# One list of transfers in due order, and the first products of a step by rows of 128

**Trace summary.** One profiled execution on the slowest core, in us unless ns is written; L12 is line 12 of the kernel. 1 busy time (PEld: TensorE's weight loads), 2 busy tenths in 40 slices (PEclk: granted clock), 3 DMA queues, 4 the chain that ended last, 5 costly groups with the idle time before them and its releaser, 6 DMA issues.

```text
span 1005.8 us, 8584 instructions
## 1 busy us (share of the span) xinstructions
PE 896.7 (89%) x2640; PEld 481.3 (48%) x2640; DVE 735.9 (73%) x1073; ACT 355.6 (35%) x488; POOL 45.9 (5%) x40
## 2 busy tenths in 40 slices
PE   0077898897997999999999989899999999999995
PEld 0033343443443444444445455565656566767552
DVE  2554685876866778676796798787987988976586
ACT  3234134223132412313043424343252434633354
POOL 0000000000000000000000000000000000000122
PEclk9998898998998999999999989999999999999998
DMA  9999999999999999999999979797989697969582
GB/s 368 420 422 422 420 420 422 418 419 420 418 421 421 420 421 420 419 394 391 409 338 423 418 311 383 291 359 291 409 291 387 238 381 289 379 242 424 195 333 84
DMA packets 58076, 370.77 MB, mean 369 GB/s; under 512 B 6448, under 2 KB 6576, under 8 KB 17328
## 3 DMA queue, kind: packets, MB, share of 16 engines
q1 hardware_dynamic: 43056, 287.39, 71.2%
q10 hardware_dynamic: 14976, 82.84, 20.4%
HBM read 366.02 MB, written 4.19 MB: 368 GB/s over the span
## 4 chain that ended last, share of the span: by engine, by line
PE 41%; DMA 4%; DVE 3%; issue 2%; ACT 1%; DVEq 0%; ACTq 0%; POOL 0%
PE resident L726 12%; PE prod L726 11%; DMA stream<-adj_t 4%; PE prod L740 4%; PE prod L742 4%; PE prod L744 4%; PE resident L742 1%; PE resident L740 1%; PE resident L744 1%; DVE pair_sum L803 1%; PE prod L698 1%; PE resident L716 1%; PE prod L704 1%; DVE stream_lo L850 0%; DVE out_acc L832 0%
## 5 line engine op out<-in xcount | busy, mean ns | idle before, releaser
L726 PE MATMUL prod<-stream,scaled 128*128 128x512 f32 x656 | 301.5, 609 | 19.6 <-DMA stream<-adj_t 18.5
L613 ACT ACTIVATE natural<-natural 128x2048 f32<-128x2048 f32 (+2 forms) x104 | 156.0, 1500 | 367.0 <-DMA natural<-adj_n 232.6
L726 PE MATMUL resident<-stream,scaled 128*128 128x512 f32 x536 | 244.7, 604 | 15.1 <-DMA stream<-adj_t 15.1
L726 PEld LDWEIGHTS prod<-stream,scaled 128*128 128x128 f32 x656 | 126.6, 196 | 174.5 <-issue 167.0
L803 DVE TENSOR_TENSOR pair_sum<-stream 128x1024 f32<-128x1024 f32 x126 | 153.9, 1221 | 65.2 <-DMA stream<-adj_t 61.8
L640 ACT ACTIVATE hi<-stream 128x1024 fp32r<-128x1024 f32 x112 | 114.9, 1056 | 181.4 <-DMA stream<-adj_t 114.1
L726 PEld LDWEIGHTS resident<-stream,scaled 128*128 128x128 f32 x536 | 101.5, 193 | 135.1 <-issue 113.4
L850 DVE TENSOR_TENSOR stream_lo<-stream,hi 128x1024 fp32r<-128x1024 f32 x112 | 133.0, 1218 | 26.5 <-ACT hi L640 26.4
L832 DVE TENSOR_TENSOR out_acc<-prod,out_acc 128x512 f32<-128x512 f32 x140 | 95.8, 687 | 64.4 <-PE prod L726 52.7
L811 DVE TENSOR_TENSOR quad_sum<-pair_sum 128x512 f32<-128x512 f32 x161 | 111.5, 692 | 18.0 <-DVE row_acc_mid L783 0.9
L740 PE MATMUL prod<-hi,s_hi 128*128 128x512 f32 x208 | 91.7, 441 | 7.7 <-DVE out_acc L832 5.1
(11 more groups left out here) (53 smaller groups left out, 554.8 us busy)
## 6 DMA issues: line engine op xcount, KB each, us to landing
stream<-adj_t SPq DMA_DIRECT2D x211, 1024.0 KB, 11.5
natural<-adj_n ACTq DMA_DIRECT2D x52, 1024.0 KB, 9.9
cache<-adj_t SPq DMA_DIRECT2D x51, 1024.0 KB, 13.8
natural<-adj_n ACTq DMA_DIRECT2D x28, 768.0 KB, 8.9
natural<-adj_n ACTq DMA_DIRECT2D x24, 256.0 KB, 7.3
xt<-x_t SPq DMA_DIRECT2D x16, 256.0 KB, 10.7
cache<-x_n SPq DMA_DIRECT2D x4, 1024.0 KB, 9.2
out<-cache SPq DMA_DIRECT2D x16, 256.0 KB, 3.5
```

Of the source, the lines that this page charges most:

```text
L613: nc.scalar.activation(piece, piece, ACT.Copy, accum_out=far_parts[:, b, n // B:n // B + 1])\
L726: ins = nc.tensor.matmul(target, scaled[:, k % 2, b, :], chunk[:, b, :], start=begin and b == 0, stop=end and b == B - 1)
```

**Starting point.**

| | before |
|---|---|
| time, median of 3 | 1004.42 us |
| profiled execution, time | 1007.78 us |
| profiled execution, span | 1005.8 us |
| TensorE busy | 896.7 us, 89% |
| VectorE busy | 735.9 us, 73% |
| ScalarE busy | 355.6 us, 35% |
| SyncE queue | 287.39 MB, 71.2% of 16 engines |
| ScalarE queue | 82.84 MB, 20.4% |
| granted TensorE clock, mean | 0.975 |

**Reference program.**

```python
degree = jnp.sum(adj, axis=1)
d_is = degree ** (-0.5)
normalized_adj = d_is[:, None] * adj * d_is[None, :]
out = normalized_adj @ (x @ weight)
y = x + out
result = (y - mean(y, axis=-1)) / sqrt(var(y, axis=-1) + 1e-5)
```

**Modification.** SyncE now issues all transfers, far pieces too, in one list that is sorted by the position at which each is due; the first row's far pieces are spread between its kept and extra blocks, and of that row one more block comes as an extra (7 for 6). Far pieces are in order of their 128 rows. For rows 0 to 6 the degrees are finished in three parts (128-row columns 0 and 1, then 2, then 3), the last two within the step that uses them. In steps 0 to 6 the first four products run together, by rows of 128, each on its own PSUM bank; the resident rows are 0 to 5 for this, and the order of rows in a step follows. One product fewer is split (67 for 68), and they are spread otherwise over steps 8 to 14. The planner's tasks change along.

```diff
--- before.py
+++ after.py
@@ -23,19 +23,24 @@
 KEPT_SLOTS = 8
 NATURAL = 3
 FAR_W = 4
-HEAD = 2
+STREAM_LEAD = 3.5
+KEPT_DUE, KEPT_STEP = 5, 1.5
+PARTS_DUE, PIECE_STEP = (8, 13, 18), 1.0
 TAIL = 2
 PREPARE_AT = S - 1 - TAIL
 
-EXTRA = 6
-RESIDENT = (3, 7, 11, 13, 14, 15)
+EXTRA = 7
+RESIDENT = (0, 1, 2, 3, 4, 5)
+EARLY = 7
+GROUP = 4
 ROTATING = 2
 RESULTS = 4
 XG = 4
 
 FIRST_SPLIT = 7
-SPLITS = {7: 4, 8: 6, 9: 8, 10: 7, 11: 8, 12: 8, 13: 12, 14: 11, 15: 4}
-SPLIT_AT = {k: [2 + 12 * n // count for n in range(count)] for k, count in SPLITS.items()}
+SPLITS = {7: 4, 8: 5, 9: 6, 10: 7, 11: 8, 12: 9, 13: 12, 14: 12, 15: 4}
+SPLIT_AT = {k: [GROUP + 10 * n // count if k < EARLY else 2 + 12 * n // count for n in range(count)]
+            for k, count in SPLITS.items()}
 HALVES_FROM = [FIRST_SPLIT] * 4 + [12] * 6 + [11] * 2
 
 
...
@@ -48,13 +53,22 @@
     return range(r, min(S, r + near(r) + 1))
 
 
+def is_there(i, k):
+
+    return i <= k <= i + near(i)
+
+
 def rows_of(k):
 
-    there = [i for i in range(k, -1, -1) if k - i <= near(i)]
+    there = [i for i in range(k, -1, -1) if is_there(i, k)]
     rest = [i for i in ((k + 1 + m) % S for m in range(S)) if i not in there]
+    if k < EARLY:
+        held = [i for i in there + rest if i in RESIDENT]
+        others = [i for i in there + rest if i not in RESIDENT]
+        return held[:GROUP] + others + held[GROUP:]
+    held = [i for i in rest if i in RESIDENT]
     if k == S - 1:
-        return there + rest
-    held = [i for i in rest if i in RESIDENT]
+        return held[:2] + there + [i for i in rest if i not in held[:2]]
     order = there + [i for i in rest if i not in RESIDENT]
     for n, i in enumerate(held[:-1 - TAIL]):
...
@@ -62,7 +76,19 @@
 
 
 ROWS = [rows_of(k) for k in range(S)]
-CACHED = [sum(i <= k <= i + near(i) for i in range(S)) for k in range(S)]
+
+
+def is_kept(k, pos):
+    return is_there(ROWS[k][pos], k)
+
+
+def degree_parts(r):
+
+    return [(0, 2), (2, 3), (3, 4)] if r < EARLY else [(0, 4)]
+
+
+DEGREES = [(r, d) for r in range(S) for d in range(len(degree_parts(r)))]
+DEGREE_AT = {part: n for n, part in enumerate(DEGREES)}
 
 
 def is_split(k, pos):
...
@@ -75,19 +101,15 @@
 
 def is_summed(k, pos):
 
-    return pos >= CACHED[k] and ROWS[k][pos] > k
+    return not is_kept(k, pos) and ROWS[k][pos] > k
 
 
 def far_pieces(r):
 
     first = r + near(r) + 1 + (EXTRA if r == 0 else 0)
     blocks = range(first, S)
-    pieces = []
-    for block in range(0, S, FAR_W):
-        inside = [j for j in blocks if block <= j < block + FAR_W]
-        if inside:
-            pieces += [(inside[0], len(inside), b) for b in range(B)]
-    return pieces
+    groups = [[j for j in blocks if block <= j < block + FAR_W] for block in range(0, S, FAR_W)]
+    return [(group[0], len(group), b) for b in range(B) for group in groups if group]
 
 
 FAR = [far_pieces(r) for r in range(S)]
...
@@ -95,21 +117,41 @@
 PIECES = [(r, *piece) for r in range(S) for piece in FAR[r]]
 
 
+def far_through(r, d):
+
+    return FAR_BEFORE[r] + len(FAR[r]) * degree_parts(r)[d][1] // B
+
+
+
+def needed_at(load):
+
+    kind, a, b = (*load, 0)[:3]
+    if kind == "stream":
+        return S * a + b - STREAM_LEAD
+    if kind == "kept":
+        return S * (a - 1) + KEPT_DUE + KEPT_STEP * (b - a)
+    if kind == "piece":
+        r, _, _, c = PIECES[a]
+        d = [c < end for _, end in degree_parts(r)].index(True)
+        due = PARTS_DUE[d] if r < EARLY else PARTS_DUE[0]
+        return S * (r - 1) + due - PIECE_STEP * (far_through(r, d) - a)
+    if kind == "xt":
+        return S * (a - 1) + 6
+
+
 def load_order():
 
 
-    out = [("xt", 0)] + [("kept", 0, j) for j in kept(0)]
-    out += [("extra", 0, 1 + near(0) + n) for n in range(EXTRA)]
-    for k in range(S):
-        streams = [("stream", k, pos) for pos in range(CACHED[k], S)]
-        rest = [("kept", k + 1, j) for j in kept(k + 1)] if k < LAST else []
-        out += streams[:RING] + rest[:HEAD]
-        room, rest = streams[RING:-TAIL], rest[HEAD:]
-        for n, stream in enumerate(room):
-            out += rest[len(rest) * n // len(room):len(rest) * (n + 1) // len(room)] + [stream]
-        out += streams[-TAIL:]
-        if k < LAST:
-            out.insert(out.index(("stream", k, S // 2)), ("xt", k + 1))
+    first = [("xt", 0)]
+    extra = [("kept", 0, j) for j in kept(0)] + [("extra", 0, 1 + near(0) + n) for n in range(EXTRA)]
+    pieces = [("piece", z) for z in range(FAR_BEFORE[1])]
+    for n, load in enumerate(extra):
+        first += [load] + pieces[len(pieces) * n // len(extra):len(pieces) * (n + 1) // len(extra)]
+    rest = [("stream", k, pos) for k in range(S) for pos in range(S) if not is_kept(k, pos)]
+    rest += [("kept", r, j) for r in range(1, S) for j in kept(r)]
+    rest += [("piece", z) for z in range(FAR_BEFORE[1], len(PIECES))]
+    rest += [("xt", r) for r in range(1, S)]
+    out = first + sorted(rest, key=needed_at)
     for g in range(XG):
         out.insert(out.index(("stream", LAST - 1, S - TAIL - XG + g)), ("x", g))
     for p in range(S):
...
@@ -242,9 +292,16 @@
 
     prepare(0)
     for k in range(S):
+        for b in range(B if k < EARLY else 0):
+            d = [b < end for _, end in degree_parts(k)].index(True)
+            for pos in range(GROUP):
+                load = ("kept", ROWS[k][pos], k) if is_kept(k, pos) else ("stream", k, pos)
+                pe.append(task(("chunk", k, pos, b), "PE", 0.86, [load, ("scale", k, d)]))
+            if b < len(degree_parts(k)) - 1:
+                finish_degree(k, b + 1)
...
@@ -542,6 +605,15 @@
                     sp.wait_ge(chunk_multiplied, multiplied(k, ROWS[k].index(row)))
                 sp.dma_start(cache[:, at, :, :], adj_t[j, r]).then_inc(kept_loaded[at], 16)
 
+            def load_piece(z):
+                if z >= NATURAL:
+                    sp.wait_ge(natural_summed, z - NATURAL + 1)
+                r, first, blocks, b = PIECES[z]
+                at = first % FAR_W * C
+                sp.dma_start(natural[:, z % NATURAL, 0:blocks * C],
+                             adj_n[r, first // FAR_W, b, :, at:at + blocks * C])\
+                    .then_inc(natural_loaded[z % NATURAL], 16)
+
             def load_x_res(g):
                 sp.wait_ge(chunk_multiplied, idle_after)
                 sp.dma_start(cache[:, IDLE[g], :, :], x_n[g]).then_inc(xres_loaded[g], 16)
@@ -558,6 +630,8 @@
                     load_x_res(load[1])
                 if load[0] == "store":
                     store(load[1])
+                if load[0] == "piece":
+                    load_piece(load[1])
                 if load[0] == "kept":
                     load_kept(load[1], load[2])
                 if load in RING_AT:
@@ -577,10 +651,11 @@
                 .then_inc(consts_ready, 1)
             pool.wait_ge(consts_ready, 3)
 
-            for r in range(S):
-                pool.wait_ge(degree_ready, r + 1)
-                nc.gpsimd.tensor_tensor(d_is[:, r, :], degree[:, :], minus_half[:, :], ALU.pow)\
-                    .then_inc(d_is_ready, 1)
...
@@ -592,36 +667,25 @@
 
         @block.scalar
         def _(act):
-            def load_far(z):
-                if z >= len(PIECES):
-                    return
-                if z >= NATURAL:
-                    act.wait_ge(natural_summed, z - NATURAL + 1)
-                r, first, blocks, b = PIECES[z]
-                at = first % FAR_W * C
-                act.dma_start(natural[:, z % NATURAL, 0:blocks * C],
-                              adj_n[r, first // FAR_W, b, :, at:at + blocks * C])\
-                    .then_inc(natural_loaded[z % NATURAL], 16)
-
             def sum_far_piece(z):
                 r, first, blocks, b = PIECES[z]
                 n = z - FAR_BEFORE[r]
+                g = n % (len(FAR[r]) // B)
                 if n == 0 and r > 0:
-                    act.wait_ge(far_reduced, r)
+                    act.wait_ge(far_reduced, DEGREE_AT[r, 0])
                 act.wait_ge(natural_loaded[z % NATURAL], 16 * (z // NATURAL + 1))
                 piece = natural[:, z % NATURAL, 0:blocks * C]
                 nc.scalar.activation(piece, piece, ACT.Copy,
-                                     accum_out=far_parts[:, b, n // B:n // B + 1])\
+                                     accum_out=far_parts[:, b, g:g + 1])\
                     .then_inc(natural_summed, 1)
-                if z >= 1:
-                    load_far(z + NATURAL - 1)
-
-            def scale_support(r):
+
+            def scale_support(r, d):
+                first, end = degree_parts(r)[d]
                 act.wait_ge(support_ready, r + 1)
-                act.wait_ge(d_is_ready, r + 1)
+                act.wait_ge(d_is_ready, DEGREE_AT[r, d] + 1)
                 if r >= 2:
                     act.wait_ge(chunk_multiplied, multiplied(r - 2, S - 1))
-                for b in range(B):
+                for b in range(first, end):
```

(113 more changed lines are left out.)

14 lines of the change are left out of this document (9 added, 5 removed).

**Estimate beforehand.** Transfers were taken to bound the kernel up to about 450 us, with TensorE setting the end after that. From 1004.4 us, 15 us for the order and 4 us for parts and groups came off: 985 us, 80% range 967 to 1004.

**Outcome.** Slower: a run takes 0.67% more time than it did.

The changed kernel takes 1010.26 us (median of 5, 1009.71 to 1013.82); beside it the kernel before takes 1004.33 us. The ratio is 1.0067, 95% interval 1.0044 to 1.009: slower by some 6 us, where 985 us were forecast. A later set of runs of the same kernel gave 1.0062 (1.0037 to 1.0086).

The account below looks back on a forecast made before the run.

Parts of the forecast that it names:

- The bound: Whole kernel: transfers near 420 GB/s bound it up to about 450 us, after that TensorE is busy almost without a break.
- 11 blocks, 27 us, came before they were due: Transfers by 445 us, kernel before: about 178 blocks moved, only some 167 needed, so 11 blocks or 27 us early.
- the 15 us of the order: Early transfers: issuing them in due order takes away part of the 27 us of early blocks, a gain of 15 us.
- the 5 blocks: Early transfers: a lead of 3.5 products and a few pieces under way, some 5 blocks or 12 us, must stay.
- The 4 us for degrees in parts and grouped products: Early step starts: half a row's far pieces move later and first products no longer wait for all four columns; gain 4 us.
- The first row's degrees: Start of the kernel: the first row's 42 us end little sooner.
- one split product fewer: Split products: their number falls by one, which costs under 1 us.
- Tail and resident rows change little: Tail and resident rows: little change, with no us given.
- The way to slower: Single list: a far piece awaiting its buffer stops streams, 1.7 us in each of 7 early rows, order gains nothing; 1016 us.

Follow-up runs that it names:

- the list alone: Changed kernel without groups of four products or degrees in parts, resident rows of the last step spread as before the change; 1009.54 us, 1.0074 of the kernel before.

**Why the prediction was wrong.**

The main cause: with the new order of transfers and rows the blocks come later by the end of step 6, not earlier, as transfers pause while SyncE stands at one entry of its list, and the later steps together don't make it good. From 60 to 508 us the changed kernel moved 182.4 MB, where the kernel before moved 185.4; the difference is 7 us at 420 GB/s. The start of the second last product of step 6 slips from 500.6 to 507.1 us, although the first product of all comes 9 us sooner. All eight traces of kernels with the one list end step 6 between 513.9 and 516.4 us, both with two queues and the old row order at 507.7 or 507.8. That neither the groups nor the parts made this loss is shown: with both left out step 6 ends at 516.4 us all the same. Nor did the late steps make it: they come after it, and with the old split counts and the old places of the resident rows in the last step put back the kernel takes 1019.93 us, 1.0165 times the kernel before. The new split counts even soften the outcome: with the old ones alone put back the time is 1.0191 times that of before.

What held step 6 stands in the trace. A far piece goes into one of three buffers, which is free once the piece three before has landed and been summed; until then SyncE issues nothing, and all that stands behind in the one list waits too. In two traces of the changed kernel the chain that ended last goes, from 428 or 422 us on, from far piece to far piece in this way and then to a block that landed only 20 us after its issue. It is the landing that is late, not ScalarE: of the 12 waits of 5 us or more at a far piece from 50 to 508 us, 11 are for a sum that began as its piece landed, and with a second set of far sums, so that ScalarE need not wait for a row's degrees, the wait near 440 us was still 14.9 us and the time 1.0058. At such waits, and at blocks that a group of products holds (up to 19.5 us), the rate falls to 279 to 334 GB/s. How much of the loss is the list's and how much that of the new orders stays open: the list was not run with the old row order, and with the new orders but far pieces on a queue of their own step 6 ended at 542.7 us and the kernel took 1043.6 us, so one queue alone is not shown to be the cause.

**The bound was right.** The prediction had the transfers bound the kernel up to 450 us. Rates of 419 to 421 GB/s appear with one queue and with two. The Trainium skill, "DMA: Bandwidth & Descriptors", section "Issuing engines are not separate DMA queues", says that transfers started by several engines share the same 16 engines and that issuing from more engines saves only issue time. The trace agrees for the rate: 421 GB/s from 60 to 130 us both before and with the list alone.

**"11 blocks, 27 us, came before they were due" failed, and with it the 15 us of the order.** So many blocks, the prediction held, the kernel before loads sooner than needed, and a list in due order gives back 15 us of it. At the end of step 5 the kernel before had moved 186.9 MB by its trace, and 181.1 MB were needed by the code: 96 blocks for products, 6 extra, 61 of far degrees, 8 kept for later columns and x. Only 5.8 MB, 5.5 blocks, were ahead, about the 5 blocks that the prediction itself said must stay. It counted the moved bytes at full rate from time nought, and left out half the kept blocks. The changed kernel has 4.2 MB ahead there, when half of row 6's far pieces count as due in step 6, so the due order saves at most 1.6 MB, 4 us, and the pauses cost more.

**The 4 us for degrees in parts and grouped products is not what came.** The prediction added them for a sooner start of each step. On one chip, with the resident rows of the last step spread, the kernel takes 1009.55 us with them and 1009.54 us without. With the last step as the change has it, the kernel without them takes 1017.14 us, 1.0144 times the kernel before, against 1.0067 and 1.0062 with them in other sets of runs; why they are worth some 8 us there and nothing here is open. The first row's degrees, which the prediction had end little sooner, end 7 us sooner (47.11 for 54.30 us), but without groups and parts the first product begins nearly as early, at 50.4 us for 48.3 and, before the change, 57.5. In the early steps groups and parts only put bytes off. Step 5 ends at 446.8 us with them, at 459.7 without and at 449.2 before the change; step 6 then takes 69.6, 56.7 and 58.5 us. Row 7's degrees are finished at once, so by the end of step 6 nothing is put off any more, and both kernels need the same 203.4 MB. The groups also hold four blocks until all four products are done: at 58 to 68 us the rate is 318 GB/s with them and 422 without.

**That one split product fewer "costs under 1 us" was mis-sized.** Where the splits stand weighs more than their number. In the kernel before, the new counts alone made it slower by 4 us (1008.99 us, 1.0041, 1.0023 to 1.0058); in the changed kernel, putting the old counts back took it to 1023.37 us (1.0191, 1.0175 to 1.0208), so there the new ones give some 13 us, nearly all in steps 8 and 9 (53.4 and 54.3 us for 60.3 and 60.4).

**"Tail and resident rows change little" failed.** The last step grew from 59.4 to 65.2 and 63.8 us, as four resident rows in a run make TensorE wait for their turned rows. Spreading them brought 60.4 us and, in two pairs on one chip, 7.6 and 3.4 us of time. In the changed kernel itself the times show no clear gain, 1.0061 for 1.0067 and 1.0062.

**The way to slower was right in kind.** The prediction's strongest way to a slower kernel, at 1016 us, was that a far piece waiting for its buffer stops the streams behind it, for one sum of 1.7 us in each of seven rows. Such waits are there, and longer, as they are for a landing and not for a sum; the prediction did not see that later steps give back. Of the lag of 8.7 us at the end of step 6 (6.2 in a second trace), steps 7 to 9 give back 11 to 12 us; steps 10 to 14 take 5 us and the last step 4 to 6 us, which leaves about the 6 us measured.

**What to carry to other kernels.**

Before an order of transfers is improved, count at each step's end what has moved against what is needed: here only 5.8 MB were ahead, so a better order had at most a few us to give. Putting bytes off is not saving them, so look at the first later point that needs them all. In one list every entry's wait is the wait of all that stand behind it, and with three buffers for far pieces the list can look no further ahead than three of them.

**What the hardware showed that wasn't expected.**

A short wait was followed by a stretch at the lower clock that cost nearly as much again. In the changed kernel TensorE ran until 502.70 us, waited 2.73 us for VectorE, and the clock granted from 505 to 511 us was 1.2 GHz, half of the full 2.4:

```profile
497.00:505.00 8.00, 5.50 (x19) 2.60 (x17) 7.55 (x11) 0.23 (x1) 0.00 (x0) 0.97 1.01 415
505.00:511.00 6.00, 5.58 (x13) 3.54 (x14) 3.95 (x7) 3.90 (x9) 1.93 (x1) 0.50 1.02 424
```

The 16 matmuls after it, the last two products of step 6, took 9.23 us; the last two of step 6 took 7.11 us before the change. The Trainium skill, "TensorE: Matmul & The Clock Gate", section "Part 1: The HAM clock gate", says that the array runs at the half rate when it has been idle and that activity releases it; the trace agrees, with 0.50 here and 1.00 again in the stretch from 516 us on. Not every short wait does this: after the 2.16 us that TensorE waited before 470.59 us the clock stayed at 1.00.

The same split counts cost 0.41% in one kernel and give 1.3% in the other: which products to split belongs to the schedule around it and has to be tuned again with it.
